# Waits on TensorE's progress put ahead of the gathers of a graph-attention kernel

### Which function is being tuned?

```python
Q_h = (x @ Wq + bq).reshape(N, H, D)
K_h = (x @ Wk + bk).reshape(N, H, D)
V_h = (x @ Wv + bv).reshape(N, H, D)
E = (edge_attr @ We + be).reshape(-1, H, D)
src, dest = K_h[src_idx], Q_h[dst_idx]
score = src * dest / jnp.sqrt(jnp.asarray(D, x.dtype)) * E
score = jnp.exp(jnp.clip(score.sum(-1, keepdims=True), -5.0, 5.0))
msg = V_h[src_idx] * score
wV = jax.ops.segment_sum(msg, dst_idx, num_segments=N)
Z = jax.ops.segment_sum(score, dst_idx, num_segments=N)
h_out = wV / (Z + 1e-06)
...
x = _layernorm(x + h_out.reshape(N, H * D), axis=-1)
```

### What does the change do?

Early gather number n (from 0) waits until TensorE has finished the products of n-3 table pairs (of all 25 at most). In the loop, each gather of group g waits for a signal of TensorE: the first for the segment sums of group g-18, the second and third for the features and the queries of group g-12, the fourth for the turned products of group g-14. The waits that were there stay.

```diff
+TABLES_BEHIND = 3
+LEAD = 13
...
             def gather_early(groups):
                 for group in groups:
                     for t in range(GROUP_TILES):
+                        made = min(group * GROUP_TILES + t - TABLES_BEHIND, TABLE_TILES // 2)
+                        if made > 0:
+                            pool.wait_ge(t_mm, made)
                         room_for(group * GROUP_TILES + t)
                         gather(kv[:, group, t, 0:DIM], x_rows, group, t, landing_of(group, t))
+
+            def keep_pace(round_, t):
+
+                if t == 0 and round_ >= SUMMED:
+                    pool.wait_ge(e_seg, round_ - SUMMED + 1)
+                if t == 1 and round_ + 1 >= 0:
+                    pool.wait_ge(e_e, round_ + 2)
+                if t == 2 and round_ + 1 >= 0:
+                    pool.wait_ge(e_q, round_ + 2)
+                if t == 3 and round_ + 1 >= TURNED:
+                    pool.wait_ge(e_turn, round_ + 1 - TURNED + 1)
...
                     for t in range(gathered_tiles(group)):
+                        keep_pace(group - LEAD, t)
                         room_for(gathered_before(group) + t)
                         gather(kv[:, slot, t, :], kv_table, group, t, landing_of(group, t))
```

### Where does the old version spend its time?

The page is one execution under the profiler, slowest core; times in us unless marked ns, Lnnn a source line. Parts: engine busy times, 40 slices in busy tenths (PEclk is TensorE's granted clock), DMA queues, the critical chain, the costliest instruction groups (busy, mean ns, idle before and its releaser), DMA issues.

```text
span 941.6 us, 24473 instructions
## 1 busy us (share of the span) xinstructions
PE 739.9 (79%) x3571; PEld 440.0 (47%) x3571; DVE 786.1 (83%) x4620; ACT 720.6 (77%) x4040; POOL 699.4 (74%) x744
## 2 busy tenths in 40 slices
PE   5988888888878868678878877778787778877864
PEld 4765555555444434344444444445444444444433
DVE  4529999999988978888878888889898889888865
ACT  2468999999987878778877877878777687878732
POOL 6777777777777777777777777777777777777772
PEclk9999999999999798988897898988979897979895
DMA  9978656655555565555654564655555565556432
GB/s 219 335 196 225 168 165 160 169 165 167 164 148 155 137 163 153 147 137 147 163 155 136 147 170 134 167 147 151 159 147 155 139 176 145 153 147 173 116 89 53
DMA packets 122304, 149.23 MB, mean 158 GB/s; under 512 B 57071, under 2 KB 90623, under 8 KB 122132
## 3 DMA queue, kind: packets, MB, share of 16 engines
q0 software_dynamic: 34736, 70.56, 29.6%
q1 hardware_dynamic: 87088, 76.15, 28.3%
q10 hardware_dynamic: 310, 0.87, 0.3%
HBM read 137.51 MB, written 9.98 MB: 157 GB/s over the span
## 4 chain that ended last, share of the span: by engine, by line
POOL 33%; issue 23%; DVE 19%; DMA 14%; DVEq 6%; PE 3%; ACT 1%; SPq 1%; POOLq 0%; ACTq 0%
POOL kv L585 33%; DMA kv<-kv_table,src_idx 12%; DVE early_t L1016 5%; DVEq L422 3%; DVE qe_t L866 3%; DVEq L1006 2%; DVE node_stage L858 2%; DVE node_stage L904 2%; DVE kq L883 2%; DVE ps_last L890 1%; DMA q_table<-node_stage 1%; DVE clipped L897 1%; DMA w_all<-biases_in 1%; DVE acc_t L923 1%; DMA kv<-x_rows_in,src_idx 1%
## 5 line engine op out<-in xcount | busy, mean ns | idle before, releaser
L585 POOL DMA_INDIRECT kv<-kv_table,src_idx x700 | 662.6, 947 | 213.3 <-issue 195.6
L685 ACT COPY early_t<-x_t 97x1 f32 x2944 | 290.6, 189 | 0.0
L1179 PE MATMUL ps_eq<-ea,w_all 128*96 128x512 f32 (+1 forms) x262 | 155.2, 677 | 55.6 <-DVE qe_t L866 53.6
L1016 DVE COPY early_t<-x_t 97x1 f32 x2944 | 193.7, 141 | 0.1
L714 ACT ACTIVATE ps_last<-clipped 128x32 f32<-128x32 f32 x196 | 39.2, 200 | 168.1 <-DVE clipped L897 166.7
L1186 PE MATMUL ps_eq<-pick_t,q_win 128*96 128x512 f32 (+1 forms) x262 | 154.6, 676 | 6.4 <-ACT e_t L709 6.0
L695 ACT ACTIVATE distance<-rel_bc,neg_part 80x512 bf16<-80x512 bf16 x196 | 138.3, 706 | 0.8 <-issue 0.8
L890 DVE TENSOR_REDUCE ps_last<-kq 128x32 f32<-128x384 f32 x196 | 108.1, 552 | 32.5 <-issue 31.5
L703 ACT ACTIVATE pick_t<-distance 80x512 f32<-80x512 bf16 x196 | 123.2, 629 | 6.2
L1222 PE MATMUL ps_qe_seg<-node_stage 128*104 128x80 f32 x784 | 95.8, 269 | 36.4 <-DVE acc_t L923 24.4
L1222 PE MATMUL ps_last<-node_stage 128*104 128x80 f32 x780 | 92.2, 263 | 36.3 <-DVE acc_t L923 24.7
(11 more groups left out here) (97 smaller groups left out, 833.3 us busy)
## 6 DMA issues: line engine op xcount, KB each, us to landing
ea<-ea_t_in SPq DMA_DIRECT2D x196, 192.0 KB
rel_bc<-rel_rows_dram SPq DMA_DIRECT2D x196, 80.0 KB
kv<-kv_table,src_idx POOLq DMA_INDIRECT x700
q_win<-q_table SPq DMA_DIRECT2D x196, 30.0 KB
kv_table<-node_stage SPq DMA_DIRECT2D x5, 576.0 KB, 5.9
x_t<-x_t_in SPq DMA_DIRECT2D x5, 480.0 KB, 14.7
node_stage<-x_rows_in SPq DMA_DIRECT2D x11, 192.0 KB, 3.9
out<-node_stage SPq DMA_DIRECT2D x11, 192.0 KB
```

The costliest lines, as they stand in the source:

```text
L585: pool.indirect_dma_start(rows[0:n, :], None, table, bass.IndirectOffsetOnAxis(ap=src_idx[0:n, tile:tile + 1], axis=0)).then_inc(semaphore ...
L685: last = nc.scalar.copy(staged(local, row), column)
L1016: last = nc.vector.tensor_copy(staged(local, row), column)
L1179: nc.tensor.matmul(ps_eq[2 * group % 3][0:DIM, 0:n], w_e, ea[:, slot, 0:n], start=True, stop=True).then_inc(e_e, 1)
```

### How long did it take before?

| what | value |
|---|---|
| time, median of 3 runs | 942.77 us (942.61 to 943.31) |
| the profiled execution's own time | 943.49 us |
| its span in the trace | 941.6 us |
| busy: TensorE, VectorE, ScalarE, GpSimd | 739.9, 786.1, 720.6, 699.4 us |
| chain that ended last | POOL 33%, issue 23%, DVE 19%, DMA 14% |
| gathers from the key-value table | 700, 662.6 us busy, 947 ns each |
| idle time of GpSimd before these | 213.3 us, of it 195.6 us "issue" |

### What was expected?

The prediction took GpSimd's issue of gathers, one every 1.25 us, to bound the kernel. It added 4.2 us for the early waits and nothing for the loop's to 942.8 us: 947.0 us, range 945.4 to 948.4.

### What happened to the run time?

New time over old: 1.0044, so close to no change.

The changed kernel took 947.21 us (median of 9 runs, 945.49 to 948.7) against 943.23 us for the kernel before in the same comparison (10 runs, 941.79 to 943.92). The ratio is 1.0044, 95% interval [1.0034, 1.0054]: 4 us slower. The profiled execution took 948.37 us, its span is 946.3 us; before the span was 941.6 us.

A forecast was written before the change was run, and what follows sets the result against it.

The forecast's parts named there:

- The step that GpSimd's stream bounds the kernel: Whole gather stream: GpSimd issues one gather every 1.25 us, so whatever delays this stream delays the end by as much.
- The step that the stream is delayed by 4.2 us: Early gathers: waits on table pairs 1 to 4 move gather 7 from 13.96 to about 18.2 us; later pairs hold none.
- The step that the loop's waits are free: Gathers in the loop: added waits are met when read and cost nothing; the tightest, gather 49, has some 2 us.
- The other side: Start: fewer gathers beside table loads bring first products 3 to 4 us sooner; delay nearly vanishes, 943 us; no chance of its own.

### Why was the prediction right?

**The main cause.** The loss is idle time put into a stream of gathers that had none to spare. GpSimd issues one gather per 1.25 us, of which it idles 0.30, with few exceptions from the first to the last. The change held gathers 4, 5 and 6 behind TensorE's first three pairs of table tiles, with idle times of 3.83, 0.86 and 0.79 us in place of 0.30 each: 3.83 + 0.86 + 0.79 - 0.90 = 4.6 us. Gather 7 started at 18.71 us and not at 13.96. The last gather started at 930.58 us and not at 925.91, 4.7 us later, and the profiled span grew by 4.7 us, from 941.6 to 946.3. The medians, from other executions as well, differ by 4.0 us (ratio 1.0044).

**The step that GpSimd's stream bounds the kernel held.** The prediction said that whatever delays the gathers delays the end by as much. Between the first gather of the loop and the last there were 874.72 us before and 874.57 us after the change. A single hold put at group 22 of the unchanged kernel, where the gathered rows lay some ten groups ahead of their use, was an idle time 7.6 us longer than the usual gap, and made the span 7.5 us longer. So a loss needs no late landing of the early rows and no later begin of TensorE's loop: a hold that touches neither is paid whole. Holds were tested at these two places, the start and group 22. No run made the stream shorter, so what a faster stream would give back is not shown.

The Trainium skill's page "Perfetto Trace Analysis", in "Identifying the Most-Contended Engine", says that the engine with the highest occupancy is to be optimized first. By that rule it would be VectorE (83% busy) and not GpSimd (74%). Here the traces do not bear the rule out: the 0.30 us in front of each of 735 gathers never shrank, before or after, and a hold of GpSimd passed to the end whole. No run changed VectorE's work, so what that would bring is open.

**The step that the stream is delayed by 4.2 us held, a little short in the trace.** It was read from the ends of pairs 1 to 4 before: gather 7 at 18.2 us. It came at 18.71. In both traces the first pair began at the same time (11.09 and 11.10 us); what moved was the third, which took 1.77 us before and 2.11 after. Its row before (start us, us, engine, line, operation):

```profile
15.06 1.77 PE L1130 MATMUL ps_qe_seg<-w_all,x_t 97*128 97x288 f32 x4
```

It ended at 16.83 us before and at 17.19 after (15.08 + 2.11), 0.36 us later, gather 6 followed 0.27 us behind it, and gather 7 one spacing behind that. The prediction's 18.2 is 0.15 us less than the same steps give from the pair's old end (16.83 + 0.27 + 1.25 = 18.35).

With the early waits alone the kernel took 946.35 us, a ratio of 1.0041. With the waits tightened so that two gathers and not four go ahead of the first pair, it took 950.16 us, 1.0078, 3.0 us more than with the change: the more gathers must go behind the first pair, the larger the loss, by roughly one spacing each.

**How close the number came is in part luck.** The prediction added 4.2 us to a median of 942.8. The medians differ by 4.0, and the median of the kernel before, taken over more runs, was 943.2. The 4.2 rests on one execution in which the first product began at 11.09 us. Where it began at 9.63, with the early waits alone, the last gather was 2.7 us late, and not 4.7. The prediction's range allowed for single long gathers and for the drain, the time behind the last gather. The drain was 15.7 to 16.1 us in six traces; the begin of the first product, which the range did not name, moved by 1.5 us.

**The step that the loop's waits are free held.** With only these the kernel took 942.86 us, a ratio of 0.9996 [0.9988, 1.0005]. No gather in the loop idled more than 0.3 us in front of it, so they were met before they were read. The prediction put the tightest, of gather 49 on the features of group 0, at a margin of some 2 us, and said that the margin would stay. Both were off, harmlessly: before, gather 49 started at 67.45 us (it had been placed at about 66, where gather 48 started) and those features ended at 64.18, a margin of 3.3; after, 72.22 and 66.46, so 5.8 us. The begin of TensorE's loop moved by 2.3 us only, while the gathers moved by 4.8; why it moved less isn't shown. The margin isn't large in every execution. With the loop waits alone TensorE's first rounds were slower, and gather 50 started at 68.59 us, 2.0 us behind the queries of group 0 that it waits for (64.61 + 2.01). With the early waits alone, where the loop has no such wait, it would have been 0.5 us (71.26 against 68.80 + 1.96).

**The other side did not happen.** It was that fewer gathers beside the loads would bring the first products 3 to 4 us sooner. The first product started at 11.10 us in the profiled execution and at 11.09 before. The first four gathers, those issued up to about 9.8 us, are the same in both kernels, so little could change ahead of it. Where only two gathers went ahead, it came at 9.78 us, 1.3 us sooner, and the loss grew all the same.

**What varies.** TensorE's first product began at 9.63 to 11.10 us in the six profiled executions. It began at 10.87 to 11.09 in the three kernels without the early waits, and at 9.63, 9.78 and 11.10 in the three with them. The kernel with 9.63 had issued its first four gathers as the kernel before does, so no wait explains its early begin; with one trace of each kernel, whether it is chance or the kernel stays open. In the kernel before nothing in the stream hangs on it; in the changed one gather 4 starts 2.5 us behind it. With the early waits alone and a first product at 9.63 us the last gather went at 928.63, 2 us earlier than with the change and a first product at 11.10. The spread of the changed kernel's 9 runs is 3.2 us, against 2.1 in the 10 beside them; that the cause is this one is argued from those two traces, and not shown run by run. One further hold belongs here: with the early waits alone gather 13 idled 0.94 us, though its table pair was long done, probably for the landing of gather 5, as at most 8 are in flight. That limit stands in the kernel before too; the prediction did not reckon with it, and in the changed kernel's own trace it holds no gather up.

### What carries over to other kernels?

Where one engine issues something at even spacing from the first to the last, look at the longest idle time before its instructions. If it is the same gap everywhere and the end lies close behind the last one, that stream is likely the clock of the kernel, whatever the busy shares say. Here a hold in it was paid in full, in its first microseconds as well as at 112 us. A wait that is already met when it is read cost nothing that could be measured in this stream; the price of an added wait is found by setting the waited-for event against the old start of the waiter, and where the events then come faster than the spacing, the first few are the ones to look at. A wait put against an event whose own time varies from run to run can make the end vary with it.

### What did the runs show of the hardware?

Each gather's 1.25 us held to within 0.01 us for almost the whole stream, with none, one, two or more waits in front of it: the 0.30 us of idle time and the 0.95 of work did not depend on the number of met waits. A few single gathers took 0.1 to 0.4 us longer (1.31 us of work for the longest inside the loop before), and one early gather took 1.82 us before and 2.04 after; over all six traces the longest early one took 1.12 to 2.04 us. What makes these longer isn't shown.

The busy time of a gather isn't its transfer. The Trainium skill's page "Perfetto Trace Analysis" says, in "DMA Instruction — SWDGE (GPSIMD)", that the profile's window of such an instruction closes when its descriptors are generated, not when the data have moved. The trace agrees in its durations: in the chain of waits of the changed kernel a piece of DMA follows the issue by some microseconds:

```profile
402.03 0.40 issue
402.43 3.50 DMA kv<-kv_table,src_idx
406.15 0.10 DVE kv L898
```

Start us, duration us, what: the gather issued at 402.43 is done by GpSimd in 0.95 us, and the chain goes on through 3.50 us of DMA before VectorE takes it up.

The chain that ended last was no measure of the bound here. GpSimd had 33% of it before, 31% with the early waits alone, 10% with the loop waits alone and 9% with both, over gathers at the same spacing. What moved it is the loop's waits, which cost nothing.
